# Layer 1's differential attention in a four-layer tower, rebuilt around queries, keys and values that stay in SBUF

## The reference, cut to the layer that changes

The tower embeds 32 images of 64 tokens each into 256 channels and sends them through four layers, each an attention-like part and a feed-forward part. All of it is float32. Only layer 1's attention part is touched. Each of its 16 heads has two query/key maps of 16 channels, both rotated by position, two softmaxes with a causal mask, and one value.

## Time and profile before

| what | us |
|---|---|
| measured time, median of 3 | 2993.63 |
| the profiled execution's own time | 2995.08 |
| its span in the profile | 2993.0 |
| a1p: first normalisation to last value | 726.9 to 878.8 |
| a1l: first load to last step of `sign` | 883.7 to 900.8 |
| a1m: first load issued; first score product | 902.1; 909.2 |
| a1m: end of the last unit's scaling | 1122.1 |
| busy in 907 to 1105: PE, DVE, ACT, POOL | 168.1, 173.8, 47.1, 117.8 |
| granted TensorE clock, 762 to 907, 907 to 1105, 1105 to 1160 | 0.91, 0.97, 0.69 |

### The profile page before, as it was taken

How to read it: one execution, slowest core, us unless ns; L and a number is a source line. 1 busy time by engine, 2 the same in 40 slices (tenths; PEclk the granted TensorE clock), 3 DMA queues, 4 the chain that set the end, 5 groups by cost and what they waited for, 6 DMA issues and landing times. The chain is left out here.

```text
span 2993.0 us, 43909 instructions
## 1 busy us (share of the span) xinstructions
PE 2307.1 (77%) x15232; PEld 1843.8 (62%) x15248; DVE 1491.6 (50%) x2966; ACT 763.1 (25%) x1587; POOL 747.3 (25%) x508
## 2 busy tenths in 40 slices
PE   5996979986977882366776699996669997772877
PEld 5664667876973552254555498996458886641565
DVE  2333862554877988854444334433411112547647
ACT  0331234541002221011113344443122223202222
POOL 0002416003015541101331211210332225404731
PEclk9998989998988996688886699998579998886989
DMA  4568944223232220000000100002132212000000
GB/s 134 216 244 223 204 118 187 68 64 99 112 112 76 79 69 5 5 7 17 0 0 4 57 15 28 14 0 70 46 122 91 91 60 86 17 29 2 0 11 28
DMA packets 154745, 210.48 MB, mean 70 GB/s; under 512 B 78365, under 2 KB 112554, under 8 KB 150570
## 3 DMA queue, kind: packets, MB, share of 16 engines
q1 hardware_dynamic: 143274, 187.44, 19.3%
q0 software_dynamic: 6144, 16.79, 1.8%
q10 hardware_dynamic: 5248, 5.24, 0.5%
HBM read 119.78 MB, written 89.65 MB: 70 GB/s over the span
## 5 line engine op out<-in xcount | busy, mean ns | idle before, releaser
L771 DVE TENSOR_TENSOR a2m_hid_lo<-a2m_act_out,a2m_hid_hi 128x512 fp32r<-128x512 f32 x128 | 88.4, 752 | 174.6 <-ACT a2m_hid_hi L759 174.6
L646 PE MATMUL a2m_pY<-a2m_w_hi,a2m_hid_hi 128*128 128x256 f32 x512 | 145.2, 284 | 0.6
L648 PE MATMUL a2m_pY<-a2m_w_hi,a2m_hid_lo 128*128 128x256 f32 x512 | 144.9, 283 | 0.0
L647 PE MATMUL a2m_pY<-a2m_w_lo,a2m_hid_hi 128*128 128x256 f32 x512 | 144.9, 283 | 0.0
L476 POOL TENSOR_TENSOR a1m_km<-a1m_qk,all_own_head 128x1024 f32<-128x1024 f32 x64 | 120.0, 1897 | 84.5 <-DMA a1m_qk<-a_qk_dram 84.5
L2644 PE MATMUL se_pY<-se_w,se_hid 128*128 128x256 f32 x640 | 138.8, 379 | 0.0
L2667 DVE COPY se_yr<-se_pY 128x256 f32<-128x256 f32 x40 | 17.0, 425 | 243.5 <-PE se_pY L2644 243.5
L754 ACT ACTIVATE a2m_act_out<-a2m_pH,a2m_b_now 128x512 f32<-128x512 f32 x128 | 87.0, 690 | 199.4 <-PE a2m_pH L648 194.7
L2644 PEld LDWEIGHTS se_pY<-se_w,se_hid 128*128 128x128 f32 x640 | 121.4, 190 | 16.3
L476 POOL TENSOR_TENSOR a_km<-a_qk,all_own_head 128x1024 f32<-128x1024 f32 x32 | 60.2, 1902 | 254.9 <-DMA a_qk<-a_qk_dram 254.9
L1687 PEld LDWEIGHTS a1p_pQK<-a1p_xT,a1p_wqk 128*128 128x128 f32 x1024 | 119.4, 196 | 2.1 <-issue 1.3
(11 more groups left out here) (642 smaller groups left out, 5965.6 us busy)
## 6 DMA issues: line engine op xcount, KB each, us to landing
a_rel_dram<-a0p_rel SPq DMA_DIRECT2D x16, 2032.0 KB, 6.4
se_w<-in_f_w SPq DMA_DIRECT2D x16, 1024.0 KB, 6.6
a_base<-a_rel_dram SPq DMA_DIRECT2D x32, 256.0 KB, 4.9
a_rel<-a_rel_dram SPq DMA_DIRECT2D x32, 256.0 KB, 4.8
f0w_w<-in_f_w SPq DMA_DIRECT2D x2, 4096.0 KB, 18.0
a_qk_dram<-a1p_qk SPq DMA_DIRECT2D x32, 256.0 KB, 2.3
a_v_dram<-a1p_vb SPq DMA_DIRECT2D x32, 256.0 KB, 2.6
a1m_qk<-a_qk_dram SPq DMA_DIRECT2D x32, 256.0 KB, 2.8
```

The lines of the kernel that those rows point to most:

```text
L646: pe.matmul(out, a[0], b[0], start=n == 0, stop=False)
L647: pe.matmul(out, a[0], b[1], start=False, stop=False)
L648: mm = pe.matmul(out, a[1], b[0], start=False, stop=n == last)
L771: dve.tensor_tensor(hid_lo[:, g % 2, n], act_out[:, n], hid_hi[:, g % 2, n].bitcast(F32), ALU.subtract).then_inc(low_made[n], 1)
```

```diff
+def attend_resident(nc, K, S, units, load, per_load, queries, keys, values, of_base, turned_rel, finish, after):
+    ring = 3
+    km, probs = S.sb("km", [P, 2, 2, 4, P]), S.sb("probs", [P, 2, 8, P])
+    pt = S.sb("pt", [P, 2, 8, P])
+    mx, rinv, cx = S.sb("mx", [P, 2, 8, 2]), S.sb("rinv", [P, 2, HEADS]), S.sb("cx", [P, 2, HEADS, HD])
+    pS = [S.ps(f"pS{s}", [P, 2, 2, 2, 2, SEQ]) for s in TWO]
+    pT = S.ps("pT", [P, 8, P])
+    pC = [S.ps(f"pC{s}", [P, HEADS, WITH_SUM]) for s in TWO]
+    loaded = [S.sem(f"loaded{n}") for n in range(ring)]
+    km_ready, scored, based, max_ready, centred, exped = (S.sem(n) for n in ("km_ready", "scored", "based", "max_ready", "centred", "exped"))
+    turned, pt_ready, context_made, rinv_ready, context_taken, finished = (
+        S.sem(n) for n in ("turned", "pt_ready", "context_made", "rinv_ready", "context_taken", "finished"))
+    wide = [P, 8, 2, SEQ]
+    def scores_of(s):
+        return pS[s].rearrange("p r c l b k -> p (r c l) b k")
+    def probs_of(s):
+        return probs[:, s].rearrange("p g (b k) -> p g b k", b=2)
+    with nc.Block() as block:
...
+        @block.gpsimd
+        def _(pool):
+            def mask_keys(u):
+                if u >= 2:
+                    pool.wait_ge(scored, u - 1)
+                pool.tensor_tensor(km[:, u % 2], bc(keys(u).unsqueeze(2), [P, 2, 4, P]), bc(K["own_four"][:].unsqueeze(1).unsqueeze(3), [P, 2, 4, P]),
+                                   ALU.mult).then_inc(km_ready, 1)
+            mask_keys(0)
+            mask_keys(1)
+            for u in range(units):
+                if u + 2 < units:
+                    mask_keys(u + 2)
+                pool.wait_ge(context_taken, u + 1)
+                finish(pool, u, cx[:, u % 2]).then_inc(finished, 1)
+        @block.tensor
+        def _(pe):
+            def scores(u):
+                s = u % 2
+                if u >= 2:
+                    pe.wait_ge(centred, u - 1)
...
+                    for r in TWO:
+                        pe.matmul(pS[s][:, r], K["ident_bf16"][:], of_base, start=True, stop=False, skip_group_check=True)
+                pe.wait_ge(km_ready, u + 1)
+                for c in TWO:
+                    for b in TWO:
+                        images = slice(64 * b, 64 * b + 64)
+                        for r in TWO:
+                            for j in TWO:
+                                rows, cols = slice(64 * r, 64 * r + 64), slice(64 * j, 64 * j + 64)
+                                mm = pe.matmul(pS[s][cols, r, c, :, b], queries(u)[rows, c, images], km[rows, s, c, j::2, images],
+                                               start=False, stop=True, skip_group_check=True)
+                mm.then_inc(scored, 1)
+            def turn(u):
+                pe.wait_ge(exped, u + 1)
+                if u:
+                    pe.wait_ge(pt_ready, 2 * u)
+                for g in range(8):
+                    mm = pe.transpose(pT[:, g], probs[:, u % 2, g], K["ident"][:])
+                mm.then_inc(turned, 1)
+            def context(u):
+                s = u % 2
+                pe.wait_ge(pt_ready, 2 * u + 2)
+                if u >= 2:
+                    pe.wait_ge(context_taken, u - 1)
+                for g in range(8):
+                    for j in TWO:
+                        for b in TWO:
+                            rows = slice(64 * b, 64 * b + 64)
+                            mm = pe.matmul(pC[s][rows, 2 * g + j], pt[rows, s, g, 64 * j:64 * j + 64], values(u, 2 * g + j)[rows],
+                                           start=True, stop=True, skip_group_check=True)
+                mm.then_inc(context_made, 1)
+            scores(0)
+            scores(1)
+            for u in range(units):
+                if u and u + 1 < units:
+                    scores(u + 1)
+                turn(u)
+                if u:
+                    context(u - 1)
+            context(units - 1)
+        @block.vector
+        def _(dve):
+            def centre(u):
+                s = u % 2
+                dve.wait_ge(scored, u + 1)
...
+                dve.tensor_reduce(mx[:, s], scores_of(s), AX, ALU.max).then_inc(max_ready, 1)
+                if u >= 2:
+                    dve.wait_ge(turned, u - 1)
+                dve.wait_ge(max_ready, u + 1)
+                dve.tensor_tensor(probs_of(s), scores_of(s), bc(mx[:, s].unsqueeze(3), wide), ALU.subtract).then_inc(centred, 1)
+            def take(u):
+                s = u % 2
+                dve.wait_ge(context_made, u + 1)
+                if u >= 2:
+                    dve.wait_ge(finished, u - 1)
+                dve.reciprocal(rinv[:, s], pC[s][:, :, HD]).then_inc(rinv_ready, 1)
+                dve.wait_ge(rinv_ready, u + 1)
+                dve.tensor_tensor(cx[:, s], pC[s][:, :, 0:HD], bc(rinv[:, s].unsqueeze(2), [P, HEADS, HD]), ALU.mult).then_inc(context_taken, 1)
...
+            centre(0)
+            for u in range(units):
+                if u + 1 < units:
+                    centre(u + 1)
+                if u:
+                    take(u - 1)
+            take(units - 1)
...
+        @block.scalar
+        def _(act):
+            for u in range(units):
+                s = u % 2
+                act.wait_ge(centred, u + 1)
+                act.activation(probs_of(s), probs_of(s), ACT.Exp).then_inc(exped, 1)
+                act.wait_ge(turned, u + 1)
+                if u >= 2:
+                    act.wait_ge(context_made, u - 1)
+                for n in TWO:
+                    act.activation(pt[:, s, 4 * n:4 * n + 4], pT[:, 4 * n:4 * n + 4], ACT.Copy).then_inc(pt_ready, 1)
...
-def diff_attention_project(nc, D, K, h, qk_dram, v_dram):
+def diff_attention_project(nc, D, K, h, qk, v):
     with Stage(nc, "a1p") as S:
...
+        wqk, wv = S.sb("wqk", [P, KC, 2, QCH * P]), S.sb("wv", [P, KC, DIM])
+        bqk, bv = S.sb("bqk", [P, 2, QCH]), S.sb("bv", [P, DIM])
+        trig, partner = S.sb("trig", [P, 2, SEQ]), S.sb("partner", [P, P])
+        xs, xT = S.sb("xs", [P, 4, DIM]), S.sb("xT", [P, KC, 2, BANK])
+        straight, crossed = S.sb("straight", [P, 3, BANK]), S.sb("crossed", [P, 2, BANK])
+        pT = [S.ps(f"pT{s}", [P, KC, P]) for s in TWO]
+        pQ, pX = ([S.ps(f"{n}{s}", [P, BANK]) for s in TWO] for n in ("pQ", "pX"))
+        pV = [S.ps(f"pV{s}", [P, DIM]) for s in TWO]
         norm = Norm(S, K, h, ready=True)
...
+        weights_in, v_summing = S.sem("weights_in"), S.sem("v_summing")
+        normed, turned, xT_ready, made, straight_ready, crossed_ready, swapped, rotated, v_made, v_ready = (
+            S.sem(n) for n in ("normed", "turned", "xT_ready", "made", "straight_ready", "crossed_ready", "swapped", "rotated", "v_made", "v_ready"))
+        groups, parts = TOKENS // BANK, 2 * QCH
+        rounds = groups * parts
+        per_image = [P, BANK // SEQ, SEQ]
+        def images(x):
+            return x.rearrange("p (i t) -> p i t", t=SEQ)
         with nc.Block() as block:
             @block.sync
             def _(sp):
...
+                for dst, src in ((wqk, "a1_wqk"), (bqk, "a1_bqk"), (trig, "rope_half"), (partner, "partner"), (wv, "a1_wv")):
                     sp.dma_start(dst[:], D[src]).then_inc(weights_in, 16)
                 sp.dma_start(bv[:], D["a1_bv"].partition_broadcast(P)).then_inc(weights_in, 16)
...
             @block.gpsimd
             def _(pool):
                 norm.on_gpsimd(pool)
+                pool.memset(v[:, :, :, HD], 1.0).then_inc(v_summing, 1)
             @block.vector
             def _(dve):
...
                 norm.on_vector(dve)
                 dve.wait_ge(norm.rstd_ready, 1)
...
+                def normalise(t):
+                    if t >= 4:
+                        dve.wait_ge(turned, t - 3)
+                    norm.tile_on_vector(dve, xs[:, t % 4], t).then_inc(normed, 1)
+                def rotate(n):
+                    g, part = n // parts, n % parts
+                    dve.wait_ge(swapped, n + 1)
+                    dve.wait_ge(straight_ready, n + 1)
+                    dve.tensor_tensor(qk[:, part, g * BANK:(g + 1) * BANK], pX[n % 2][:], straight[:, n % 3], ALU.add).then_inc(rotated, 1)
+                for t in range(4):
+                    normalise(t)
+                dve.wait_ge(weights_in, 96)
+                for n in range(rounds):
+                    g, part = n // parts, n % parts
+                    bias = bqk[:, part // QCH, part % QCH:part % QCH + 1]
+                    dve.wait_ge(made, n + 1)
+                    if n >= 2:
+                        dve.wait_ge(swapped, n - 1)
+                    dve.scalar_tensor_tensor(images(crossed[:, n % 2]), images(pQ[n % 2]), bias, bc(trig[:, 1].unsqueeze(1), per_image),
+                                             ALU.add, ALU.mult).then_inc(crossed_ready, 1)
+                    if n >= 3:
+                        dve.wait_ge(rotated, n - 2)
```

(167 more changed lines are left out.)

56 lines of the change are left out of this document (4 added, 52 removed).

## The result

The changed kernel takes 3064.85 us (median of 4 runs, 3055.52 to 3071.91), the kernel before 2992.57 us (2991.02 to 2994.47): slower, ratio 1.0235, 95% interval 1.0212 to 1.0259. The profiled execution of the changed kernel took 3055.52 us, the fastest of its four, with a span of 3053.7 us, 60.7 more than the span before.

A forecast was written before the change was run, and what follows sets the result against it. It took layer 1's new loop to be bound by a ring through GpSimd's queue, 8.8 us a unit: 70 more for the loop, less 40, 11 and 5 saved, gives +14 and 3008 us, range 2968 to 3052.

The forecast's parts named there:

- The ring: Layer 1's attention loop: masking for scores(u+2) stands behind finish(u-1), which waits for context(u-1); loop 283 us, 70 more than before.
- the projection with the stages beside it: From the end of layer 0 to layer 1's first score product: forecast to save 56 us.
- the sum: Whole kernel: 70 - 40 - 11 - 5 = +14 us, slower; chance 0.62 for slower, 0.25 for faster.
- the forecast of 8.8 us for a unit: Layer 1's attention loop: one unit costs all steps of the turn one after another, 8.8 us.
- context, turning and scores: TensorE's products in one unit of layer 1's loop: context about 2.1 us, turning 1.09, scores about 1.2.
- the steps of VectorE and GpSimd with their handovers: In one loop unit: VectorE 0.8 us, GpSimd's small operations 1.0, bias 0.35, masking 1.90, handovers 0.35.
- The allowance of 10 us for the start of the loop: Layer 1's attention loop: filling the pipeline adds 10 us to 31 x 8.8.
- the clock may dip: Layer 1's loop: TensorE's clock may dip where it idles near half of each unit; no size given.
- the forecast 40 us: Layer 1's projection: one permutation product replaces the second, permuted set; four groups take 110 us, saving about 40 with the start.
- forecast as 16: Beside layer 1's projection: lambda stage and drain of stores give back about 11 us, the loop's first load and masking 5.

## Why the prediction was wrong

The forecast was 3008 us, range 2968 to 3052; measured were 3064.85. The ring was found, but that the side came out right was luck, since the ring alone did not make the kernel slower. At full clock it cost the loop 43 us, and the projection with the stages beside it saved 65, which together is 22 us faster. Slower it became by the two costs that the sum did not have, 62 us for the clock and about 33 in layer 0. With the clock held up the kernel took 2999.54 us, 0.2% more than the kernel before, and layer 0's 33 us are still in it.

**The main cause: a ring through GpSimd's in-order queue, and the half-rate clock that its idle time brings.** The new loop (32 units, each a tile of 128 tokens and half of the channels) keeps VectorE and GpSimd busy for about 3 us a unit and TensorE, at full clock, for 4.5, but GpSimd masks the keys of unit u+2 only after it has finished unit u-1. That finish waits for VectorE's scaling, this for the context product, and the context is the last thing that TensorE does before it needs those keys. So every unit pays products, scaling, finish and masking one after the other: 9.89 us instead of 6.26, and 318.6 us for the loop instead of 212.9. With the masking put one unit earlier in GpSimd's queue, and nothing else changed, the loop took 153.9 us and the kernel 2895.52 us, 169 less than the changed kernel and 3.4% less than the kernel before. The step of the prediction that found the ring was right, and so was adding up the steps of one turn: the forecast of 8.8 us for a unit at full clock stands against 7.82 measured when the clock was held up (8.1 in the turns between the first and last units). Too high in it were context, turning and scores, 4.4 us against 4.1 from the first start to the last end, since the three overlap at their seams; the steps of VectorE and GpSimd with their handovers, 4.4 us against 4.0. The allowance of 10 us for the start of the loop was too small: 256.2 - 31 x 7.82 = 13.8.

**The step that failed: "the clock may dip" stood beside the sum without a number, so the term was nothing.** TensorE waited for masked keys for 3.1 to 3.7 us in each unit of about 10, and the granted clock was 0.63 over the whole loop, near the lower of its two levels (1.2 of 2.4 GHz, 0.5). The scores, right after the wait, then took 1.99 us instead of 1.10 and the turning 1.76 to 1.97 instead of 1.09; the context took 3.60 us in one turn of four and 2.04 to 2.24 in the others, against 2.04. On average that is about 2.2 us more for a turn (1.99, 1.9 and 2.5 against 1.10, 1.09 and 2.04), and as the products lie on the ring, all of it shows: 10.24 us for a turn against 8.1 at full clock. With the wait filled by 32 bf16 products that nothing reads, the clock was 0.98, the loop took 256.2 us and the kernel 2999.54 us, 65 less than the changed kernel. The missing term is 318.6 - 256.2 = 62 us, the largest. The kernel before already had a row for it: right after its loop, with TensorE busy for half of the time (27.6 of 55 us), the clock was 0.69. The kind of the products is not the cause: the same ones ran at 0.97 once they did not wait. The Trainium skill describes this under "TensorE: Matmul & The Clock Gate", in "HAM oscillation — how this bites in real kernels": a loop whose bursts of products are separated by waits of some microseconds falls back to half rate in every turn. The trace agrees, with 0.63 and the scores behind the wait at 1.98 to 1.99 us; there the cause was a load, here another engine's queue.

**What the forecast did not have: 33 us in layer 0, which the diff does not touch.** The change adds a constant of 16 bytes for each partition ahead of nearly all other tiles. It moves them by 32 bytes, and the targets of layer 0's loads, rows of 64 values or 256 bytes that lie at multiples of 256 bytes before, then cross such a multiple. Those loads land in 6.3 us instead of 4.8, and TensorE waits 47 us for them instead of 31. The kernel before with this constant alone took 3022.94 us, 31 more than without; the changed kernel without it among the constants took 3031.07, and with padding to a shift of exactly 256 bytes 3031.9, against 3064.85. With a shift of 64 bytes, or of 32 and two unused DRAM tensors, it took 3057, so the cost is 25 to 34 us. In the trace of the kernel before with the constant, 27 of the 28 us more lie in layer 0. In the profiled execution of the changed kernel layer 0 was only 16 us longer; that was the fastest of four, and the medians give about 33. That slower landing goes with the place of the targets is shown; that the crossing of the 256-byte multiple itself is the cause fits all the runs, but no run moved these targets alone. The Trainium skill's "DMA: Bandwidth & Descriptors", "How a descriptor splits into AXI transactions", says that the first transaction of a descriptor that does not start at a multiple of 256 bytes starts at the multiple below. By that a row of 256 bytes that starts 32 past one would need two transactions instead of one; this is an estimate from that page. It speaks of reads; here what moved was the place that is written, with the reads as before, and the runs show the cost there.

**What was right.** The projection and the stages beside it were forecast to save 56 us and saved 65: the time from the end of layer 0 to the first score product fell from 194.4 to 129.1. The projection was bound by TensorE as forecast (104.4 of 112.1 us busy from 746.0 to 858.1) and saved the forecast 40 us (151.9 to 112.1). The other 25 us, forecast as 16, lie beside it: the lambda stage took 8.1 us instead of 17.1, since GpSimd's addition of the bias to all of `h`, 9.31 us, left it, and a VectorE step that had run beside that addition took 0.29 us instead of 8.78.

**The sum.** The forecast was +14. The clock adds 62, the shifted tiles 33; the ring at full clock was 43 instead of 70, so 27 less, and the projection's part 9 less. That is 14 + 62 + 33 - 27 - 9 = 73, and 72 were measured. The 33 is from medians and the other terms are from single traces, so that it comes out to 1 us is partly luck.

## What to carry to other kernels

Where an engine works ahead for one neighbour and behind for another in one in-order queue, draw the queue's order as a ring through the other engines: if work for a later unit stands behind the finish of an earlier one, add up the whole turn, and move the early work one place forward before anything else is tuned. When a turn leaves TensorE idle for some microseconds in each ten, price its products at the lower clock too, from rows of the same trace, as they are on the path: here that was 62 of the 72 us. And a new small tile ahead of the others is a change to every stage: compare the landing times of loads in stages that the diff does not touch.

## What the runs showed of the hardware that was not expected

Loads in rows of 256 bytes landed in 4.6 to 4.9 us with SBUF targets at multiples of 256 bytes, and in 5.9 to 6.5 us with targets 32 or 64 bytes past one; the reads from DRAM were the same. The whole kernel took 25 to 34 us more for it. Why the cost is so large was not looked into. At a clock of 0.97, sixteen f32 products of 64x64 by 128 columns over all four quarters of the array, 32 records, took 1.03 us to the start of the next work, and 32 products of 64x64 by 17 columns, 64 records, 2.04 us, 32 ns a record. A VectorE step that takes 0.29 us alone took 8.78 us when it started beside a GpSimd addition of 9.31 us. In the ring at the lower clock the scores took 1.98 to 1.99 us right after waits of 3.1 to 3.7 us, and in three turns of four the clock was back within the same turn.
